# Exponentials of the last attention in two halves of 128 keys, each released by its own matmul

## Chip, cores and metric

The kernel runs on all eight cores of one Trainium2 chip. Every core holds two of the sixteen sequences of 256 tokens and computes the whole network for them; no core waits for another. The metric is the device time of the slowest core in microseconds (us).

## The reference

Four layers of attention and feed-forward network, each followed by a residual addition and a layer normalisation over 256 features. The change is in the fourth attention, the last one, which has 32 query heads of 8 dimensions over 8 key and value heads, so that four query heads share one key head:

```python
q = (hidden_states @ wq.T).reshape(b, s, N_HEADS, HEAD_DIM)
k = (hidden_states @ wk.T).reshape(b, s, N_KV, HEAD_DIM)
v = (hidden_states @ wv.T).reshape(b, s, N_KV, HEAD_DIM)
q = apply_rope(q, cos, sin)
k = apply_rope(k, cos, sin)
k = jnp.repeat(k, group, axis=2)
v = jnp.repeat(v, group, axis=2)
scores = jnp.einsum('bqhd,bkhd->bhqk', q, k) * scale
attn = jax.nn.softmax(scores, axis=-1)
out = jnp.einsum('bhqk,bkhd->bqhd', attn, v)
out = out.reshape(b, s, HIDDEN)
return out @ wo.T
```

After it come the last feed-forward network (256 to 688 to 256 features, gated by silu, weights looked up in a table of 16 values) and the store.

## The kernel before

The second and the fourth attention are both made by `heads_stage` (line 1106), with other arguments; only the fourth has `heads > kv_heads`, which is `SHARED_KEYS`. In this text the fourth is meant unless another is named.

The 64 heads of a core's two sequences are worked on two at a time, as 32 pairs. Each pair's scores are made twice by TensorE:

- `scores(p)` (line 1398) gives queries by keys, two matmuls of 512 columns into two of the eight PSUM banks. VectorE takes the maxima over the keys (L1618) and writes them into a spare column of the padded queries. The step waits for the maxima of pair p-2, whose banks it overwrites.
- When four pairs have their maxima, `turn("max")` transposes the padded queries (L1371) and ScalarE copies them out of PSUM (L1519). The same bank is used by `turn("q")`, which turns the next queries.
- `scoresT(p)` (L1422) comes six slots after `scores(p)`. It gives keys by queries, with the maximum already subtracted: for each of the two tiles of 128 keys (`t`) one matmul of 512 columns (two heads by 256 queries), into a bank of its own. Both banks together are `home_T(p)`. For the first 27 pairs this home is the same two banks 4 and 5; the last five alternate between these and two banks that `scores` has left.
- `exponentials(p)` on ScalarE (L1535) is one Exp of 128 x 1024 over both banks into one of four buffers in `probs`, and increments `probs_ready`. Before `scoresT(p)` overwrites the home, TensorE waits until `probs_ready` is p (p-1 for the last five).
- `values(n)` (L1450), sixteen small matmuls for the two pairs 2n and 2n+1, multiplies the probabilities by the values and, in a column of ones, sums them. ScalarE copies the result of four pairs (L1542), TensorE turns it back (`unstack`, L1463), and VectorE divides (L1625, L1631).

Each engine works through its own queue in program order. The order is a list of steps, one slot for each pair, from which every engine takes its part; for a slot it is: the copy and transposition of queries where due, `scores(slot)`, `turn("max")` in the second slot of each four, `scoresT(slot-6)`, a piece of work that belongs to the next stage (`beside`, here the rounding of the last network's weights, L273 on ScalarE and L278 on VectorE), `values` after every even pair, `unstack` after every fourth. So TensorE's `values(n)` stands behind `scoresT(2n+2)`.

The second attention is causal and has three further matmuls with masks; there `scores` has a second wait, on `first_tile_read`, between its matmuls (L1398 and L1376).

Of the kernel before, what the change touches and what calls it, by code (L numbers as in the profile page):

```python
# [29 lines left out]
ACT = mybir.ActivationFunctionType  # L30
AX = mybir.AxisListType

P = 128
# [12 lines left out]
def wait(eng, sem, per, b, k):  # L46


    if per * b + k > 0:
        eng.wait_ge(sem, per * b + k)  # L50
# [1052 lines left out]
PROB_PAIRS = 4  # L1103


def heads_stage(nc, m_, i, turned_x, norm, bank, handed_over, consts, heads, kv_heads, dims, scale, w, split, rope, rooms, causal=False, beside=Beside()):
# [15 lines left out]
    PAIRS = SEQS * heads // 2  # L1122
    PER_SEQ = PAIRS // SEQS
    PER_GROUP = PER_BLOCK
    GROUPS = PAIRS // PER_GROUP
    QUADS = PAIRS // 2
    OUTPUTS = QUADS // 2
    K_TURNS, Q_TURNS = KV_BLOCKS // 2, BLOCKS // 2
    K_RING = min(4, SEQS * K_TURNS)
    SHARED_KEYS = heads > kv_heads  # L1130
    spans = ((0, 0, P), (P, 0, TOK)) if causal else ((0, 0, TOK), (TOK, 0, TOK))
    spans_T = ((0, 0, TOK), (TOK, P, TOK)) if causal else ((0, 0, TOK), (TOK, 0, TOK))
    WIDTH = P + TOK if causal else 2 * TOK
# [10 lines left out]
    def kv_block(b):  # L1144

        return b * KV_BLOCKS // BLOCKS
# [11 lines left out]
    for slot in range(PAIRS + LAG + 4):  # L1158
        g, at = divmod(slot, PER_GROUP)
# [37 lines left out]
    def alone(s, kb, j):  # L1197

        return kT[:, (K_TURNS * s + kb // 2) % K_RING, kb % 2, j]
# [15 lines left out]
    first_n = SEQS * i  # L1215
# [22 lines left out]
    def home_T(p):  # L1238

        return pS[1] if p >= PAIRS_ALONE and (p - PAIRS_ALONE) % 2 == 0 else pST  # L1240
# [74 lines left out]
    def tensor(pe):  # L1315
# [88 lines left out]
        def scoresT(p):  # L1404

            s, pair = of_pair_T(p)
            if p % PER_GROUP == 0:
                pe.wait_ge(turn_copied, turn_count["max", s, pair[0][0] // 2])

            home = home_T(p)  # L1410
            if p < PAIRS_ALONE:
                wait(pe, probs_ready, 1, p, 0)
            else:
                pe.wait_ge(probs_ready, p - 1)
            if p == PAIRS_ALONE:

                pe.wait_ge(max_ready, PAIRS)
            if SHARED_KEYS:

                (b, j), _ = pair  # L1420
                for t in range(TILES):
                    last = pe.matmul(home[:, t].rearrange("p (b q) -> p b q", b=2), alone(s, kv_block(b), j)[:, t * P:(t + 1) * P],  # L1422
                                     qT[:, s, b:b + 2], start=True, stop=not causal, skip_group_check=True)
            else:
                for t, (at, start, end) in enumerate(spans_T):
                    for n, (b, j) in enumerate(pair):
                        last = pe.matmul(home[:, n, at:at + end - start], alone(s, kv_block(b), j)[:, t * P:(t + 1) * P], qT[:, s, b, start:end],
                                         start=t == 0, stop=not causal, skip_group_check=True)
            if causal:
                for n in range(2):  # L1430
                    diagonal = home[:, n, 0:3 * P].rearrange("p (b q) -> p b q", q=P)[:, 0:3:2]
                    last = add_mask(diagonal, consts["mask_kq"])
            last.then_inc(scoresT_ready, 1)

        def values(n):

            s, pair = of_pair_T(2 * n)
            four = pair + of_pair_T(2 * n + 1)[1]
            if n % 2 == 0:
                if n == 0:  # L1440
                    pe.wait_ge(v_copied, SEQS)
                wait(pe, quads_copied, 1, n // 2, 0)

            pe.wait_ge(probs_ready, 2 * n + 2)
            bank = halves(pV)
            for t, (at, start, end) in enumerate(spans_T):
                for g, (b, j) in enumerate(four):
                    weights = probs[:, (2 * n + g // 2) % PROB_PAIRS]
                    moving = weights[:, t, TOK * (g % 2):TOK * (g % 2 + 1)] if SHARED_KEYS else weights[:, g % 2, at:at + end - start]
                    last = pe.matmul(bank[QUAD * g:QUAD * (g + 1), n % 2, start:end], v[:, s, t, PER_BLOCK * kv_block(b) + j], moving,  # L1450
                                     start=n % 2 == 0 and t == 0, stop=t == TILES - 1, tile_position=(0, QUAD * g), skip_group_check=True)
            last.then_inc(values_done, 1)
# [39 lines left out]
    def scalar(act):  # L1492
        def x_split(s):
            turned_x.to_hi(act, nc, first_n - SEQS + s, X_BANKS[s])

        def values_in(s):

            if s == 0:
                act.wait_ge(set_up, 3)
            act.wait_ge(v_ready, s + 1)  # L1500
            nc.scalar.copy(v[:, s, :, :, 0:dims], halves(pV)[:, :, 0:K_COLS].rearrange("p t (h d) -> p t h d", d=dims)).then_inc(v_copied, 1)

        def split_hi(n):

            s, t = divmod(n, TILES)
            act.wait_ge(rotated_ready, n + 1)
            q = rotated[:, n % 2, 0:Q_COLS].rearrange("p (h d) -> p h d", d=dims)
            k = rotated[:, n % 2, Q_COLS:SIDES].rearrange("p (h d) -> p h d", d=dims)
            q_to = slots_of(q_pad, s, t)[:, :, 0:GUARD].rearrange("p h (n d) -> p h n d", d=dims)[:, :, 0:3:2]
            k_to = slots_of(k_pad, s, t)[:, :, 0:2 * dims].rearrange("p h (n d) -> p h n d", d=dims)  # L1510
            nc.scalar.copy(q_to, q.unsqueeze(2).to_broadcast([P, heads, 2, dims])).then_inc(hi_ready, 1)
            nc.scalar.copy(k_to, k.unsqueeze(2).to_broadcast([P, kv_heads, 2, dims])).then_inc(hi_ready, 1)

        def turn(k):

            which, s, i = k
            act.wait_ge(turned, turn_count[k])
            if which != "k":
                nc.scalar.copy(qT[:, s, 2 * i:2 * i + 2].rearrange("p b q -> p (b q)"), bank_of[k]).then_inc(turn_copied, 1)  # L1519
                return  # L1520
            if turn_count[k] == 1:
                act.wait_ge(set_up, 4)
            if K_TURNS * s + i >= K_RING:
                act.wait_ge(scoresT_ready, PER_GROUP * (K_TURNS * s + i + 1 - K_RING))
            for j in range(0, PER_BLOCK, 2):
                last = nc.scalar.copy(own_rows(s, i, j), halves(bank_of[k])[SLOT * j:SLOT * (j + 1)])
            last.then_inc(turn_copied, 1)

        def exponentials(p):

            act.wait_ge(scoresT_ready, p + 1)
            if p >= PROB_PAIRS:

                act.wait_ge(values_done, (p - PROB_PAIRS) // 2 + 1)
            nc.scalar.activation(probs[:, p % PROB_PAIRS], home_T(p)[:, :, 0:WIDTH], ACT.Exp, scale=scale).then_inc(probs_ready, 1)  # L1535

        def copy_quads(n):

            act.wait_ge(values_done, 2 * n + 2)
            if n >= 2:  # L1540
                act.wait_ge(unstacked, n - 1)
            nc.scalar.copy(stackedO[:, n % 2].rearrange("p a q -> p (a q)"), pV).then_inc(quads_copied, 1)  # L1542

        def turned_out(s):

            act.wait_ge(o_turned, s + 1)
            nc.scalar.copy(flat(oT(HI, s)), TURN_OUT[s]).then_inc(oT_hi, 1)

        def values(n):
            if n % 2 == 1:  # L1550
                copy_quads(n // 2)

        def besides(slot):
            beside.scalar(act, slot, beside_slots)

        return {"x_split": x_split, "v": values_in, "split": split_hi, "turn": turn, "scoresT": exponentials, "values": values,
                "turn_out": turned_out, "beside": besides}

    def vector(dve):
# [22 lines left out]
        def turn(k):  # L1582

            which, s, i = k
            if which != "k":
                return
            dve.wait_ge(turned, turn_count[k])
            if turn_count[k] == 1:
                dve.wait_ge(set_up, 4)
            if K_TURNS * s + i >= K_RING:  # L1590
                dve.wait_ge(scoresT_ready, PER_GROUP * (K_TURNS * s + i + 1 - K_RING))
            for j in range(1, PER_BLOCK, 2):
                last = dve.tensor_copy(own_rows(s, i, j), halves(bank_of[k])[SLOT * j:SLOT * (j + 1)])
            last.then_inc(k_copied, 1)
# [59 lines left out]
    def gpsimd(pool):  # L1654
# [21 lines left out]
        def besides(slot):  # L1676
# [1 line left out]

        return {"set_pads": set_pads, "clear": clear_others, "sides": sum_rotated, "out": measure, "beside": besides}

    leaves = {0: (oT_lo, 1), 1: (norm.z_ready, first_n + 1), 2: (max_ready, PAIRS) if causal else (probs_ready, PAIRS), 3: (o_ready, OUTPUTS) if causal else (probs_ready, PAIRS),
              4: (probs_ready, PAIRS), 5: (probs_ready, PAIRS), 6: (oT_lo, 2), 7: (norm.z_ready, first_n + 2)}
    return Stage(schedule, sync, tensor, scalar, vector, gpsimd, leaves)


# [1368 lines left out]
```

## Time and profile before

| | |
|---|---|
| median of three runs | 592.08 us (591.6 to 592.59) |
| the profiled execution | 594.87 us |
| its slowest core (4), first to last instruction | 593.1 us |
| its other cores | 583.5 to 589.5 us |
| TensorE busy on core 4 | 483.9 us (82%) |
| VectorE, ScalarE, GpSimd busy | 436.6, 295.6, 174.5 us |
| the last attention's transposed scores, first to last start, core 4 | 481.7 to 550.2 us |

The page is of the slowest core. The difference between the profiled execution's time and its span is 1.8 us, which lies outside the first and the last instruction. "Idle before" in a row is the time for which the engine stood still ahead of the instruction, with the one whose end released it. PE is TensorE, PEld its weight load, DVE VectorE, ACT ScalarE.

### The profile page before, as it was taken

What the parts mean: (1) busy time and instruction counts of PE and PEld (TensorE: products, weight loads), DVE (VectorE), ACT (ScalarE), POOL (GpSimd) and SP (SyncE); (2) the same over time, 40 slices, a digit from 0 to 9 for tenths busy, and PEclk for the clock granted to TensorE, in tenths of its full rate; (3) what the DMA queues carried; (4) which work ended last, traced back from release to release, by engine and by line L of the source; (5) the groups of instructions that cost most, each with busy time, mean ns of one, the idle gap of its engine ahead of it and who ended that gap; (6) DMA issues with size and microseconds to landing.
All of it is one profiled execution on the core that took longest, in us unless ns stands there. A gap on an engine that the chain in (4) does not pass through costs nothing.

```text
span 593.1 us, 9242 instructions; the slowest of 8 cores (583.5 to 593.1 us)
## 1 busy us (share of the span) xinstructions
PE 483.9 (82%) x3418; PEld 412.3 (70%) x3418; DVE 436.6 (74%) x783; ACT 295.6 (50%) x535; POOL 174.5 (29%) x167
## 2 busy tenths in 40 slices
PE   2797999989699987687678759798488778998894
PEld 2786999879588986565468647687477645555793
DVE  3685889998656778998937876799857776664543
ACT  2462655546245865599946721000035356676531
POOL 0121203595500373633511159137002310000101
PEclk9998999989799998879888996999699899999998
DMA  8478321000001220112102110010001100200001
GB/s 236 150 190 229 107 77 54 2 14 15 27 1 31 71 86 13 62 63 64 62 14 68 41 67 1 27 55 27 1 4 43 55 8 20 80 1 1 1 2 36
DMA packets 12428, 31.23 MB, mean 53 GB/s; under 512 B 2400, under 2 KB 4832, under 8 KB 12000
## 3 DMA queue, kind: packets, MB, share of 16 engines
q1 hardware_dynamic: 10560, 25.27, 14.6%
q0 software_dynamic: 1536, 4.72, 2.2%
q10 hardware_dynamic: 288, 0.66, 0.4%
q8 instruction: 28, 0.46, 0.3%
q14 instruction: 16, 0.13, 0.1%
HBM read 27.75 MB, written 2.88 MB: 52 GB/s over the span
## 4 chain that ended last, share of the span: by engine, by line
PE 49%; DVE 28%; ACT 9%; issue 8%; DMA 3%; POOL 2%; DVEq 0%; POOLq 0%; SPq 0%; ACTq 0%
PE banks L849 9%; DVE all_lut_buffers L563 5%; PE banks L867 4%; PE banks L2335 4%; PE banks L2366 3%; PE banks L2252 3%; ACT a_probs L1535 3%; PE banks L1450 3%; PE banks L2313 2%; PE banks L1422 2%; PE banks L1833 2%; PE banks L1398 2%; PE banks L1371 2%; DVE a_big L1998 2%; DVE all_shared L1953 2%
## 5 line engine op out<-in xcount | busy, mean ns | idle before, releaser
L584 POOL TENSOR_SCALAR all_lut_bit<-all_lut_buffers 128x384 uint8<-128x384 bf16 (+1 forms) x36 | 43.5, 1208 | 110.3 <-DVE all_lut_buffers L563 75.1
L541 ACT ACTIVATE all_lut_buffers<-all_lut_low_bit,all_lut,all_lut_steps 128x384 f32<-128x384 bf16 x96 | 66.0, 704 | 6.7 <-DVE all_lut_buffers L563 6.7
L563 DVE COPY_PREDICATED all_lut_buffers<-all_lut_bit,all_lut_buffers 128x384 f32<-128x384 uint8 x84 | 66.4, 790 | 2.7 <-ACT all_lut_buffers L541 1.5
L709 POOL TENSOR_TENSOR all_rstd<-all_mean_var,all_eps 128x2 f32<-128x2 f32 x16 | 3.3, 208 | 200.8 <-DVE all_mean_var L699 195.8
L1535 ACT ACTIVATE a_probs<-banks 128x1024 f32<-128x1024 f32 (+1 forms) x48 | 45.8, 956 | 16.0 <-PE banks L1422 12.5
L1618 DVE TENSOR_REDUCE a_q_pad<-banks 128x4 f32<-128x1024 f32 x32 | 38.7, 1222 | 13.8 <-PE banks L1398 13.7
L849 PE MATMUL banks<-all_xT,f_act 128*128 128x256 f32 x280 | 45.6, 295 | 2.5 <-DVE all_xT L759 2.5
L849 PE MATMUL banks<-all_xT,f_mul 128*128 128x256 f32 x280 | 43.6, 287 | 0.0
L849 PEld LDWEIGHTS banks<-all_xT,f_act 128*128 128x128 f32 x280 | 38.6, 196 | 3.8 <-DVE all_xT L759 3.6
L1398 PE MATMUL banks<-a_kT,a_qT 128*128 128x512 f32 x96 | 36.0, 448 | 6.4 <-DVE a_q_pad L1616 5.7
L849 PEld LDWEIGHTS banks<-all_xT,f_mul 128*128 128x128 f32 x280 | 38.6, 195 | 0.0
L867 PE MATMUL banks<-f_down,f_h 128*128 128x256 f32 (+2 forms) x184 | 30.7, 295 | 9.1 <-DVE f_h L921 9.1
L2435 ACT ACTIVATE a_probs<-banks 128x512 f32<-128x512 f32 x32 | 19.1, 596 | 37.6 <-PE banks L2319 37.5
L2335 PE MATMUL banks<-a_v,a_probs 128*128 128x130 f32 x256 | 35.9, 285 | 2.2 <-DVE a_o L2526 2.2
L2335 PEld LDWEIGHTS banks<-a_v,a_probs 128*128 128x128 f32 x256 | 33.9, 201 | 5.1 <-issue 4.4
L2252 PE MATMUL banks<-all_xT,a_q 128*128 128x256 f32 x192 | 33.0, 315 | 3.3 <-DVE a_q L278 3.2
L867 PEld LDWEIGHTS banks<-f_down,f_h 128*128 128x128 f32 (+2 forms) x184 | 24.8, 191 | 12.4 <-DVE f_h L921 11.6
L2252 PEld LDWEIGHTS banks<-all_xT,a_q 128*128 128x128 f32 x192 | 27.8, 211 | 3.9 <-DVE a_q L278 3.5
L2426 ACT ACTIVATE a_qT<-banks,a_biases 128x256 fp32r<-128x256 f32 x32 | 15.2, 474 | 28.5 <-PE banks L2252 28.5
L1859 PE MATMUL banks<-all_ident,a_big 128*128 128x128 f32 x128 | 19.2, 323 | 12.4 <-DVE a_big L1998 12.4
L2366 PE MATMUL banks<-a_out,a_oT 128*128 128x256 f32 x192 | 27.3, 292 | 2.0 <-DVE a_oT L2459 2.0
L2313 PE MATMUL banks<-a_qT,a_kT 128*128 128x256 f32 x192 | 28.7, 286 | 0.0
(230 smaller groups left out, 1236.9 us busy)
## 6 DMA issues: line engine op xcount, KB each, us to landing
all_shared<-in_a_q SPq DMA_DIRECT2D x4, 512.0 KB, 10.6
a__26112_54<-in_a_out SPq DMA_DIRECT2D x3, 512.0 KB, 12.0
all_shared<-in_f_act SPq DMA_DIRECT2D x1, 1024.0 KB, 7.4
all_shared<-in_f_mul SPq DMA_DIRECT2D x1, 1024.0 KB, 10.1
all_shared<-in_f_down SPq DMA_DIRECT2D x1, 1024.0 KB, 13.1
a__26112_54<-in_f_act SPq DMA_DIRECT2D x2, 512.0 KB, 9.4
a__26112_54<-in_f_mul SPq DMA_DIRECT2D x2, 512.0 KB, 7.7
a__26112_54<-in_f_down SPq DMA_DIRECT2D x2, 512.0 KB, 4.1
```

The lines of the kernel that those rows point to most:

```text
L541: self.nc.scalar.activation(self.leaf(c, v), self.low_bit[:, c % 2], ACT.Identity, scale=self.steps[:, v:v + 1], bias=self.lut[:, 2 * v:2 ...
L563: dve.copy_predicated(to, self.bit[:, c % 2, 3 - bit], of).then_inc(self.merged, 1)
L584: pool.tensor_scalar(to, of, self.THRESHOLDS[k], None, ALU.is_ge).then_inc(self.compared, 1)
L849: last = pe.matmul(pH(n)[:, side], weights[:, wp, c, m * P:(m + 1) * P], turned.xT[:, b, xp, c], start=side == 0 and c == 0 and (wp, xp) = ...
L867: last = pe.matmul(pD(b)[:, t], h[rows, hp, n % H_RING, t * P:(t + 1) * P], w["down"][rows, wp, m], start=m == 0 and t == 0 and (wp, hp) = ...
L1398: last = pe.matmul(of_tile(p, t), qT[:, s, b, t * P:(t + 1) * P], two_alone(s, kb, first)[:, :, start:end], start=True, stop=not causal, s ...
L1535: nc.scalar.activation(probs[:, p % PROB_PAIRS], home_T(p)[:, :, 0:WIDTH], ACT.Exp, scale=scale).then_inc(probs_ready, 1)
L1618: dve.tensor_reduce(to, pS[p % 2][:].rearrange("p t (j q) -> p t j q", j=2), AX.X, ALU.max, negate=True).then_inc(max_ready, 1)
L2252: last = pe.matmul(out, weights[:, wp, c], xT[:, par, xp, c], start=c == 0 and wp == xp == HI, stop=c == DC - 1 and wp == LO)
L2313: pe.matmul(pST[h % 2][:, t], kT[:, par, kp, t * P:(t + 1) * P], qT[:, qp, h], start=t == 0 and kp == qp == HI, stop=False, skip_group_che ...
L2335: last = pe.matmul(pV[:, t, 0:V_COLS], probs[:, h % WIDE_PROBS, kt, t * P:(t + 1) * P], v[:, par, kt], start=t == 0 and kt == 0, stop=kt = ...
L2366: last = pe.matmul(pOut[:, t], oT[:, op, h // 2 % 2, n, t * P:(t + 1) * P], w["out"][:, wp, head], start=head == 0 and t == 0 and op == wp ...
```

## The change

With `SHARED_KEYS` the exponentials of a pair become two activations of 128 x 512, one for each tile of 128 keys and so one for each bank. Each of the two matmuls of `scoresT` increments `scoresT_ready` by itself, and each activation waits for its own one. Each of the two matmuls waits for the same half of the pair before (for the last five: of the pair before that) instead of the whole. All counts of the two semaphores are doubled for the stage. The second attention is built as before, with `HALVES` at 1.

```diff
+    HALVES = 2 if SHARED_KEYS else 1
...
-            if p < PAIRS_ALONE:
-                wait(pe, probs_ready, 1, p, 0)
-            else:
-                pe.wait_ge(probs_ready, p - 1)
+            before = p if p < PAIRS_ALONE else p - 1
+            if HALVES == 1:
+                wait(pe, probs_ready, 1, before, 0)
...
                 for t in range(TILES):
-                    last = pe.matmul(home[:, t].rearrange("p (b q) -> p b q", b=2), alone(s, kv_block(b), j)[:, t * P:(t + 1) * P],
-                                     qT[:, s, b:b + 2], start=True, stop=not causal, skip_group_check=True)
+
+                    if before > 0:
+                        pe.wait_ge(probs_ready, HALVES * (before - 1) + t + 1)
+                    pe.matmul(home[:, t].rearrange("p (b q) -> p b q", b=2), alone(s, kv_block(b), j)[:, t * P:(t + 1) * P],
+                              qT[:, s, b:b + 2], start=True, stop=True, skip_group_check=True).then_inc(scoresT_ready, 1)
+                return
...
-            pe.wait_ge(probs_ready, 2 * n + 2)
+            pe.wait_ge(probs_ready, HALVES * (2 * n + 2))
...
-                act.wait_ge(scoresT_ready, PER_GROUP * (K_TURNS * s + i + 1 - K_RING))
+                act.wait_ge(scoresT_ready, HALVES * PER_GROUP * (K_TURNS * s + i + 1 - K_RING))
...
         def exponentials(p):
 
-            act.wait_ge(scoresT_ready, p + 1)
             if p >= PROB_PAIRS:
 
                 act.wait_ge(values_done, (p - PROB_PAIRS) // 2 + 1)
-            nc.scalar.activation(probs[:, p % PROB_PAIRS], home_T(p)[:, :, 0:WIDTH], ACT.Exp, scale=scale).then_inc(probs_ready, 1)
+            for half in range(HALVES):
+                act.wait_ge(scoresT_ready, HALVES * p + half + 1)
+                of = slice(half, half + 1) if HALVES == 2 else slice(0, 2)
+                nc.scalar.activation(probs[:, p % PROB_PAIRS, of], home_T(p)[:, of, 0:WIDTH], ACT.Exp, scale=scale).then_inc(probs_ready, 1)
```

The waits with which the following stage takes over the banks (`leaves`) are scaled in the same way.

## Rows read from the trace of the kernel before

**Rows 1.** The cores: first to last instruction, mean granted TensorE clock.

```profile
core 0: 584.2 us, clock 0.938
...
core 4: 593.1 us, clock 0.933
```

**Rows 2.** Busy time by stretch, core 4: PE, PEld, DVE, ACT, POOL, clock, DMA share, GB/s.

```profile
481.70:505.00 23.30, 19.36 (x127) 10.83 (x125) 14.02 (x16) 15.59 (x21) 0.00 (x0) 0.93 0.06 18
505.00:537.00 32.00, 29.60 (x218) 16.94 (x216) 21.83 (x29) 22.17 (x29) 0.00 (x0) 1.00 0.11 38
537.00:552.80 15.80, 13.31 (x126) 7.94 (x125) 7.39 (x17) 10.02 (x12) 0.90 (x2) 1.00 0.01 2
```

**Rows 3.** Line 1422 (scoresT) on core 4: durations, and what its waits were for.

```profile
L1422 PE MATMUL banks<-a_qT,a_kT x64: 389/397/501, 481.7 to 550.2; 128*128 128x512 f32 x64
its engine sat idle before it (us, times) until:
  ACT a_probs L1535: 10.1, 16
```

**Rows 4.** Timeline, the ordinary four pairs: start, length, instruction, idle before.

```profile
510.40 0.71 PE L1398 MATMUL banks<-a_kT,a_qT 128*128 128x512 f32 x2
511.01 0.70 PE L1422 MATMUL banks<-a_qT,a_kT 128*128 128x512 f32 x2
...
513.21 0.63 PE L1422 MATMUL banks<-a_qT,a_kT 128*128 128x512 f32 x2
...
513.88 1.03 ACT L1535 ACTIVATE a_probs<-banks 128x1024 f32<-128x1024 f32 x1 [0.51 <-PE banks L1422]
...
514.03 0.71 PE L1398 MATMUL banks<-a_kT,a_qT 128*128 128x512 f32 x2
...
514.96 0.73 PE L1422 MATMUL banks<-a_qT,a_kT 128*128 128x512 f32 x2 [0.21 <-ACT a_probs L1535]
...
515.62 1.07 PE L1450 MATMUL banks<-a_probs,all_shared 128*32 128x256 f32 x16
```

**Rows 5.** The page's group of the exponentials of 128 x 512, first attention.

```profile
L2435 ACT ACTIVATE a_probs<-banks 128x512 f32<-128x512 f32 x32 | 19.1, 596 | 37.6 <-PE banks L2319 37.5
```

**Rows 6.** Timeline, a cast of weights in ScalarE's queue and what follows it.

```profile
504.20 0.83 ACT L273 CAST f_act<-all_shared 128x768 fp32r<-128x768 f32 x1
504.74 0.62 PE L1422 MATMUL banks<-a_qT,a_kT 128*128 128x512 f32 x2
504.92 0.59 ACT L1542 COPY a_stackedO<-banks 128x512 f32<-128x512 f32 x1
505.40 1.03 ACT L1535 ACTIVATE a_probs<-banks 128x1024 f32<-128x1024 f32 x1
505.65 0.63 PE L1463 MATMUL banks<-all_ident,a_stackedO 128*128 128x128 f32 x4 [0.29 <-ACT a_stackedO L1542]
```

**Rows 7.** Timeline, the first three pairs.

```profile
483.02 1.02 ACT L1535 ACTIVATE a_probs<-banks 128x1024 f32<-128x1024 f32 x1
484.10 0.73 PE L1422 MATMUL banks<-a_qT,a_kT 128*128 128x512 f32 x2 [1.12 <-ACT a_probs L1535]
484.68 0.63 PE L1398 MATMUL banks<-a_kT,a_qT 128*128 128x512 f32 x2
485.95 0.74 PE L1422 MATMUL banks<-a_qT,a_kT 128*128 128x512 f32 x2 [0.65 <-ACT a_probs L1535]
```

**Rows 8.** Timeline, TensorE behind the copies of the second sequence's keys.

```profile
501.68 0.63 PE L1371 MATMUL banks<-all_ident,a_q_pad 128*128 128x128 f32 x4 [1.53 <-ACT a_kT L1526]
```

**Rows 9.** Timeline, pairs 24, 26, 29 and 31.

```profile
536.42 0.70 PE L1422 MATMUL banks<-a_qT,a_kT 128*128 128x512 f32 x2 [0.77 <-ACT a_probs L1535]
...
540.36 0.73 PE L1422 MATMUL banks<-a_qT,a_kT 128*128 128x512 f32 x2 [0.68 <-ACT a_probs L1535]
...
548.91 1.07 PE L1450 MATMUL banks<-a_probs,all_shared 128*32 128x256 f32 x16 [0.30 <-ACT a_probs L1535]
...
551.76 1.07 PE L1450 MATMUL banks<-a_probs,all_shared 128*32 128x256 f32 x16 [1.11 <-ACT a_probs L1535]
```

**Rows 10.** Timeline of the second attention: a satisfied wait ahead of the second line here.

```profile
264.90 0.28 PE L1376 MATMUL banks<-all_mask_qk,all_ident_bf 128*128 128x256 bf16 x1
264.94 0.36 PE L1398 MATMUL banks<-a_kT,a_qT 128*128 128x256 f32 x1
```

**Rows 11.** Busy time by stretch of 2 us, core 4, columns as in rows 2.

```profile
486.00:488.00 2.00, 2.00 (x18) 0.84 (x18) 1.35 (x2) 1.64 (x2) 0.00 (x0) 0.64 0.00 0
488.00:490.00 2.00, 2.00 (x13) 1.22 (x6) 1.01 (x2) 0.00 (x0) 0.00 (x0) 0.51 0.67 178
```

**Rows 12.** Line 1422 on core 0.

```profile
L1422 PE MATMUL banks<-a_qT,a_kT x64: 388/397/501, 474.4 to 541.4; 128*128 128x512 f32 x64
```

**Rows 13.** Timeline, VectorE in the ordinary four pairs.

```profile
513.41 1.23 DVE L1618 TENSOR_REDUCE a_q_pad<-banks 128x4 f32<-128x1024 f32 x1 [1.03 <-PE banks L1398]
```

More of the change, by code:

```diff
@@ L1421, in scoresT @@
                 for t in range(TILES):
-                    last = pe.matmul(home[:, t].rearrange("p (b q) -> p b q", b=2), alone(s, kv_block(b), j)[:, t * P:(t + 1) * P],
-                                     qT[:, s, b:b + 2], start=True, stop=not causal, skip_group_check=True)
[L1424 to L1428, printed above, removed]
+                    if before > 0:
[3 more added lines that the diff above has]
+                return
+            for t, (at, start, end) in enumerate(spans_T):
+                for n, (b, j) in enumerate(pair):
+                    last = pe.matmul(home[:, n, at:at + end - start], alone(s, kv_block(b), j)[:, t * P:(t + 1) * P], qT[:, s, b, start:end],
+                                     start=t == 0, stop=not causal, skip_group_check=True)
             if causal:
@@ L1590, in turn @@
             if K_TURNS * s + i >= K_RING:
-                dve.wait_ge(scoresT_ready, PER_GROUP * (K_TURNS * s + i + 1 - K_RING))
+                dve.wait_ge(scoresT_ready, HALVES * PER_GROUP * (K_TURNS * s + i + 1 - K_RING))
             for j in range(1, PER_BLOCK, 2):
@@ L1679, in gpsimd @@
         return {"set_pads": set_pads, "clear": clear_others, "sides": sum_rotated, "out": measure, "beside": besides}
-    leaves = {0: (oT_lo, 1), 1: (norm.z_ready, first_n + 1), 2: (max_ready, PAIRS) if causal else (probs_ready, PAIRS), 3: (o_ready, OUTPUTS) if causal else (probs_ready, PAIRS),
-              4: (probs_ready, PAIRS), 5: (probs_ready, PAIRS), 6: (oT_lo, 2), 7: (norm.z_ready, first_n + 2)}
+    leaves = {0: (oT_lo, 1), 1: (norm.z_ready, first_n + 1), 2: (max_ready, PAIRS) if causal else (probs_ready, HALVES * PAIRS), 3: (o_ready, OUTPUTS) if causal else (probs_ready, HALVES * PAIRS),
+              4: (probs_ready, HALVES * PAIRS), 5: (probs_ready, HALVES * PAIRS), 6: (oT_lo, 2), 7: (norm.z_ready, first_n + 2)}
     return Stage(schedule, sync, tensor, scalar, vector, gpsimd, leaves)
```

## Prediction

> **What bounds the kernel now.** I read the list of cores first: the clocks are alike and the spans differ by 9 us [rows 1], but that difference is older than the last attention, since the stretch of its transposed scores takes 68.5 us on core 4 (481.7 to 550.2) [rows 3] and 67.0 us on core 0 (474.4 to 541.4) [rows 12]. So what this stage gains on one core it gains on all. Then the busy times by stretch: TensorE is busy for 29.60 of 32.00 us in the middle of the stage, ScalarE for 22.17 and VectorE for 21.83; before and after the middle TensorE has more idle time, 3.9 of 23.3 us and 2.5 of 15.8 us [rows 2]. TensorE's queue is the bound, with pauses in it. The view of line 1422 names most of the pauses: its engine waited 10.1 us in 16 places for the exponentials [rows 3]. That figure adds the idle time of the matmuls and of their weight loads, which overlap, so it isn't what can be had; for that I went through the timeline pair by pair.
>
> **The loop that is cut.** For 27 pairs the home is one pair of banks, so that scoresT(p), exponentials(p), scoresT(p+1) form a chain. In the ordinary case [rows 4] the matmuls of pair 13 start at 513.21, the Exp at 513.88 and ends at 514.91, the matmuls of pair 14 start at 514.96, although TensorE had issued the scores at 514.03 and was free 0.47 later, at 514.50. A whole turn of the chain is thus 0.05 + 0.73 + 0.04 + 1.03, some 1.85 us, against a mean of 68.5/31 = 2.2 us for a pair: it binds only where TensorE's other work between two pairs is short.
>
> **What the change adds.** An Exp of 128 x 512 took 0.596 us in the first attention [rows 5], one of 128 x 1024 takes 1.03 us. Instructions of ScalarE that follow without a pause overlap by 0.11 us: the cast that starts at 504.20 lasts to 505.03, the copy behind it starts at 504.92; it lasts to 505.51 and the Exp starts at 505.40 [rows 6]. So two halves take 2 x 0.596 - 0.11 = 1.08 us, 0.06 more than one whole, and the first half is out after 0.60. Over 32 pairs that is 1.9 us of ScalarE, which is idle for 9.8 of 32 us [rows 2]; it costs only where TensorE waits for something that stands behind an Exp. The Trainium skill ("ScalarE: Activation LUTs", section on what a table load costs) has 186 ns + 0.833 ns per element for an ACTIVATE with immediate operands, less about 93 ns between neighbours. By that the pair costs 1.13 us for 1.04 us, 0.09 more instead of 0.06, and the sum below would be at most 0.2 us smaller.
>
> A matmul of 512 columns takes 0.39 us behind other matmuls and 0.50 us directly behind a wait, where its weight load is bare [rows 3]. A second matmul that still has to wait therefore pays up to 0.11 us once more. Whether a wait that is already satisfied costs something between the two matmuls is not visible in this stage. The nearest rows are the second attention's scores, with such a wait between two matmuls that start 0.04 us apart [rows 10]. I take nothing; the upper bound is 0.16 us each, the bare load plus the 0.05 from a semaphore to its matmul.
>
> **The sum, place by place.** In each I let the first matmul go when TensorE is free and the first half is out, the second when the second half is out or 0.22 us behind the first; the next step follows 0.33 us after a second matmul that waited.
> - Pairs 6, 14 and 22, of the kind shown. The first half of pair 13's Exp can start as soon as its own matmul is done (513.21 + 0.40, then 0.04), at 513.64, ends at 514.24, and the second runs to 514.73. So pair 14's matmuls go at 514.50 and 514.78 and `values` at 515.11, not 515.62 [rows 4]. 0.5 us each less a little: 3 x 0.48 = 1.44.
> - Pairs 4, 12, 16 and 20: scores at 510.40, free at 510.87, matmuls only at 511.01 [rows 4]. The wait of 0.14 goes: 4 x 0.17 = 0.68, with the shorter start of the matmuls.
> - Pairs 10 and 18, where a cast of 0.83 us stands in ScalarE's queue. There TensorE is held by the copy that `unstack` needs [rows 6], and that stands behind cast and Exp. The Exp before them starts earlier by half a pair, which moves the copy from 504.92 to 504.76, and the next Exp no longer holds the matmuls: 2 x 0.29 = 0.58.
> - The first three pairs [rows 7]. The table load ends at 483.0 and then it is the bare chain: 484.10 and 485.95 are waits of 1.12 and 0.65. With halves: Exp halves out at 483.62 and 484.11, matmuls 483.68 and 484.16, halves of pair 1 out at 484.82 and 485.31, scores(8) at 484.5, matmuls of pair 2 at 484.95 and 485.36, `values` at 485.7 instead of 486.61: 0.90.
> - The second sequence's keys. Their copies on ScalarE stand behind an Exp that no half of a matmul releases sooner (a copy of queries is ahead of it), and TensorE waits 1.53 us for them [rows 8]. The longer pair of halves costs 0.06 here.
> - Pair 24 and the rest [rows 9], where `scores` runs out and TensorE has little to fill in. Pair 24 (wait 0.77): 0.32. Pair 26 (0.68): its two matmuls at 539.35 and 539.84, 0.53 more. The Exp of pair 27 stands behind a copy: -0.06. `values` of 28 and 29 (at 548.91) is released by halves of which the first starts under the second matmul: 0.24. The last `values` (551.76, a wait of 1.11) ends two such steps later: 0.30. Together 1.33.
>
> 0.90 + 1.44 + 0.68 + 0.58 - 0.06 + 1.33 = 4.87 us. All of it lies on the path: `values` of the last pairs is followed by the transposition for the next network, whose start moves with it, and the last network has no transfer or other engine in front of it that was waiting. What is late next is TensorE itself. VectorE follows it: between two maxima of 1.23 us it stood idle for 1.03 us [rows 13], so its maxima come as early as the scores do.
>
> The profiled execution, 594.87 us of which 593.1 is the span, would come to about 590.0. The median of the runs shown, 592.08 us, is 2.8 lower than it, without a difference in this stage that I know of. I take the same gain off the median: **587.2 us**.
>
> **Rivals.**
> *A, the halves don't overlap.* The overlap rows have a satisfied wait between two different instructions; if the semaphore between the halves makes the second start 0.05 us after the end of the first, a pair takes 1.25 us and the second half is out 0.17 later. Where a second matmul waits for it (pairs 6, 14, 22, 10, 18, 1, 2 and the five last places, twelve in all) some 0.1 each is lost, 1.2 to 1.3 us in sum: 588.5 us. Against it: the Exp of rows 6 also has waits ahead of it and overlaps.
>
> *B, a stretch at the lower clock goes too.* On core 4 the granted clock was 0.64 and 0.51 in the two stretches from 486 to 490 us, so that most of them ran at 1.2 instead of 2.4 GHz [rows 11]. They came behind the chain of the first three pairs, in which TensorE stood still for 1.12 and 0.65 us [rows 7]. Core 0 has the same program and is 1.5 us faster in this stage [rows 3, 12]. With halves these pauses shrink to some 0.6 us, and the slow stretch may not come: 1.5 us more on the slowest core, 585.7 us. Against it: it may come all the same, or later, and the cores differ in it already. The Trainium skill ("TensorE: Matmul & The Clock Gate", section on the clock gate) has it that activity releases the throttle and idle time brings it back; by that rule this would happen on those cores that had the stretch. The trace agrees in so far as the pauses come first.
>
> *C, slower: the wait in the middle costs on every pair.* If TensorE loads the second matmul's weights only when its own wait has been passed, each of the 31 pairs with waits pays 0.11 for the bare load, 0.05 for the semaphore and perhaps another 0.04 for the increment of the first: 0.2 x 31 = 6.2 us against 4.9. The result is 593.4 us. It decides from 0.16 us per pair on. For it: 0.50 against 0.39 us [rows 3]. Against it: the pair of 0.04 us [rows 10].
>
> *D, the freed waits come back at the copies.* TensorE arrives earlier at `turn` and `unstack`, which wait for copies on ScalarE [rows 6], and those stand behind the halves in one queue. If everything from the ordinary and the cast periods returns there (1.44 + 0.68 + 0.58), 2.2 us are left: 589.9 us. Against it: the copies' own sources are matmuls that also come earlier.
>
> *E, no effect*, since the second half is the last to finish in both versions and the gain shrinks to noise.
>
> **How the numbers follow.** Forecast as summed 0.50; A 0.12; B 0.19; C 0.06; D 0.08; E 0.05. The forecast's own spread, hundredths put together over some 16 places, is 1 us either way. B sets the lower end with a little to spare, 585.2; D the upper, 590.0. Some of each case falls outside its figure, so the range holds about 0.8. A measurement of this kernel tells 0.2%, 1.2 us, from no change; faster by more than that are the forecast, A, B and D: 0.89; within it E: 0.05; slower C: 0.06.
>
> **What would show it.** Right: Line 1535 has 64 activations of about 0.60 us in this stage, pairs starting 0.49 apart; the idle time on the exponentials before line 1422 falls from 10.1 us to under 4; from the first to the last matmul of line 1422 it is about 63.9 us on a core with the slow stretch (68.5 less all of the sum but its last 0.30) and 62.4 on one without; the last network takes as long as before. Wrong: halves 0.65 apart (A); matmuls of line 1422 at 0.50 throughout, with gaps of 0.1 to 0.2 before the second (C); idle time moved to lines 1371 and 1463 (D); the stage shorter but the network behind it longer; or a gain on the other cores and none on the slowest.

## The result, and the profile after

The changed kernel has a median of 588.6 us beside 592.3 us of the kernel before; the ratio is 0.9932, with a 95% interval of 0.9909 to 0.9954. That is 4.0 us less (2.7 to 5.4), where 4.9 were forecast; 587.2 was the forecast of the median, 585.2 to 590.0 the range. One of the changed kernel's four runs (618.1 us) was in a slower state, with the cores of one die at a clock of 0.79 to 0.84; the ratio leaves it out, and the other three have a median of 588.4 us.

A median moves with the slowest core, and cores of one run differ by up to 10 us before this stage begins. So I time the stage itself in each trace: from the first matmul of `scoresT` (L1425, before L1422) to the transposition L748 that opens the last network. First the profile after, core 1, the slowest: the row of the line and that of the transposition in the timeline.

```profile
L1425 PE MATMUL banks<-a_qT,a_kT x64: 388/397/505, 480.6 to 544.3; 128*128 128x512 f32 x64
its engine sat idle before it (us, times) until:
  ACT a_probs L1540: 5.0, 13
...
546.73 0.66 PE L748 MATMUL banks<-all_ident,all_x_all 128*128 128x128 f32 x4
```

546.73 - 480.6 is 66.1 us; the other cores have 66.1 to 66.3, but for one with 67.5. The kernel before has 69.5 on four cores, as on core 0, where the transposition is at 543.92 and the first matmul at 474.4 [rows 12], and 71.0 to 71.1 on the four others:

```profile
543.92 0.66 PE L748 MATMUL banks<-all_ident,all_x_all 128*128 128x128 f32 x4
```

So the stage is 3.35 us shorter at the full clock. From L748 to the start of the last normalisation it takes 35.4 us on every core of every kernel below, as before. The idle time on exponentials went from 10.1 us in 16 places [rows 3] to 5.0 in 13.

The ordinary four pairs, in the timeline of core 1. The rows are of pairs 5 and 6, which are of the same kind as pairs 13 and 14 in [rows 4]: the matmuls at 490.60 answer to those at 513.21.

```profile
490.60 0.64 PE L1425 MATMUL banks<-a_qT,a_kT 128*128 128x512 f32 x2
...
491.09 1.09 ACT L1540 ACTIVATE a_probs<-banks 128x512 f32<-128x512 f32 x2 [0.33 <-PE banks L1425]
...
491.43 0.72 PE L1399 MATMUL banks<-a_kT,a_qT 128*128 128x512 f32 x2
...
491.98 0.75 PE L1425 MATMUL banks<-a_qT,a_kT 128*128 128x512 f32 x2
...
492.23 0.19 PEld L1425 LDWEIGHTS banks<-a_qT,a_kT 128*128 128x128 f32 x1 [0.28 <-ACT a_probs L1540]
...
492.66 0.59 PEld L1453 LDWEIGHTS banks<-a_probs,all_shared 128*32 128x32 f32 x16 [0.24 <-issue]
```

The activations begin 0.49 us after their matmuls (before 0.67), take 1.09 together, and `values` follows 2.06 us after the matmuls of the pair ahead instead of 2.41. The first matmul of pair 6 no longer waits; the second still does, and its weights are loaded only at 492.23. The first three pairs, for [rows 7]:

```profile
481.92 2.27 ACT L1540 ACTIVATE a_probs<-banks 128x512 f32<-128x512 f32 x4
482.57 0.99 PE L1425 MATMUL banks<-a_qT,a_kT 128*128 128x512 f32 x2 [0.68 <-ACT a_probs L1540]
...
483.86 0.88 PE L1425 MATMUL banks<-a_qT,a_kT 128*128 128x512 f32 x2
```

Four activations take 2.27 us. ScalarE pauses once among them, for 0.10 us ahead of pair 1, so here it is nearly the bound. The wait for the keys' copies [rows 8] is unchanged at 1.53 us:

```profile
497.69 0.63 PE L1372 MATMUL banks<-all_ident,a_q_pad 128*128 128x128 f32 x4 [1.53 <-ACT a_kT L1529]
```

And the end, for the last of [rows 9]: the last `values` still waits 1.00 us.

```profile
545.73 1.07 PE L1453 MATMUL banks<-a_probs,all_shared 128*32 128x256 f32 x16 [1.00 <-ACT a_probs L1540]
```

### The profile page after: what moved, and what is told of

It reads as the page before. It is cut to its first block, busy times and chain, and to the rows that moved or that the text cites. A ratio compares the mean times of both kernels' runs of the same rounds, so it can differ in the third digit from the quotient of the medians.

```text
span 587.0 us, 9274 instructions; the slowest of 8 cores (580.1 to 587.0 us)
## 1 busy us (share of the span) xinstructions
PE 480.6 (82%) x3418; PEld 410.8 (70%) x3418; DVE 436.5 (74%) x783; ACT 297.2 (51%) x567; POOL 174.9 (30%) x167
## 4 chain that ended last, share of the span: by engine, by line
PE 49%; DVE 26%; ACT 9%; issue 8%; DMA 4%; POOL 3%; DVEq 0%; POOLq 0%; ACTq 0%
PE banks L849 8%; DVE all_lut_buffers L563 5%; PE banks L2340 4%; PE banks L867 4%; PE banks L2371 3%; PE banks L2257 3%; PE banks L1453 3%; PE banks L2318 3%; PE banks L1399 2%; PE banks L1838 2%; PE banks L1425 2%; PE banks L1372 2%; ACT a_probs L1540 2%; DVE a_big L2003 2%; DVE all_shared L1958 2%
## 5 line engine op out<-in xcount | busy, mean ns | idle before, releaser
L541 ACT ACTIVATE all_lut_buffers<-all_lut_low_bit,all_lut,all_lut_steps 128x384 f32<-128x384 bf16 x96 | 66.1, 706 | 7.0 <-DVE all_lut_buffers L563 7.0
L563 DVE COPY_PREDICATED all_lut_buffers<-all_lut_bit,all_lut_buffers 128x384 f32<-128x384 uint8 x84 | 66.3, 789 | 2.9 <-ACT all_lut_buffers L541 1.6
L1540 ACT ACTIVATE a_probs<-banks 128x512 f32<-128x512 f32 (+1 forms) x80 | 47.9, 644 | 10.6 <-PE banks L1425 5.9
```

The source lines that it names most:

```text
L541: self.nc.scalar.activation(self.leaf(c, v), self.low_bit[:, c % 2], ACT.Identity, scale=self.steps[:, v:v + 1], bias=self.lut[:, 2 * v:2 ...
L563: dve.copy_predicated(to, self.bit[:, c % 2, 3 - bit], of).then_inc(self.merged, 1)
L1540: nc.scalar.activation(probs[:, p % PROB_PAIRS, of], home_T(p)[:, of, 0:WIDTH], ACT.Exp, scale=scale).then_inc(probs_ready, 1)
```

## Experiments

In the tables a stage time is that from the first matmul of `scoresT` to L748, at full clock and on cores with a slow stretch in the stage.

**The change again, and each part alone.** Three kernels against the change, run beside it. The split alone:

```diff
                     if before > 0:
-                        pe.wait_ge(probs_ready, HALVES * (before - 1) + t + 1)
+                        pe.wait_ge(probs_ready, HALVES * before)
...
-                act.wait_ge(scoresT_ready, HALVES * p + half + 1)
+                act.wait_ge(scoresT_ready, HALVES * (p + 1))
```

`e2_act_side` has only the first of these two edits, so that ScalarE goes by halves and TensorE by pairs; `e3_pe_side` has only the second. All three have the two waits ahead of an activation in the order of the change.

> The changed kernel once more, as the measure for the three runs beside it. I time the stage from the first matmul of scoresT to the transposition (L748) that opens the last network: 69.5 us on cores of the kernel before without a slow stretch, 71.1 on those with one; 66.2 and 67.5 in the changed kernel. Theory T (the chain through home_T is cut, 3.4 us in the stage, the rest of the gain is fewer slow stretches) expects 66.2 us again and at most two of the eight cores with a slow stretch, median 588 to 589. The rival, that the rare slow stretch was chance, expects about four of eight cores with 67.7 us.

> Only the split: two activations for each pair, but both wait for both matmuls, and both matmuls of the next pair wait for both activations. T: the chain is as before with 0.06 us more per pair, which counts only in the 16 or so places where TensorE waits for exponentials: stage 70.3 to 70.6 us, 0.8 to 1.1 more than before, median 593. The rival that ScalarE has idle time enough to hide it says 69.5; the rival that two activations don't overlap behind a wait (0.17 each) says 72.

> ScalarE's side alone: each activation is released by its own matmul, but both matmuls of the next pair wait for both activations. T: the first Exp starts 0.59 us after its matmul instead of 0.77, less 0.06 for the split: 0.12 us at each of some 16 places, stage 67.6 to 68.0 us. A rival that the gain is all on this side expects 66.2; one that it is all on TensorE's side expects no less than 69.5.

> TensorE's side alone: each matmul waits for its half of the pair before, but both activations wait for both matmuls. T: behind the last half only one matmul is left instead of two, 0.50 instead of 0.73 us, less 0.06 for the split: 0.17 us at each of some 16 places, less where a copy on ScalarE is the last to come: stage 66.9 to 67.6 us. The two sides together with the split must give the 3.4 us of the whole. The rival that the gain is all on ScalarE's side expects 69.5 or more.

| kernel | stage, full clock | with slow stretch | ratio to before (95%) |
|---|---|---|---|
| before | 69.5 | 71.1 | |
| e1, split only | 71.55 | 73.1 | 1.0022 (1.0004 to 1.0040) |
| e2, ScalarE's side | 69.05 | 70.6 | 0.9999 (0.9977 to 1.0020) |
| e3, TensorE's side | 68.85 | 70.1 | 0.9994 (0.9973 to 1.0016) |
| e0, the change | 66.2 | 67.5 | 0.9921 (0.9891 to 0.9951) |

By whole runs neither half of the idea can be told from the kernel before; together they can. The stage times, which agree within 0.2 us from core to core at the same clock, show 0.45 us less for ScalarE's side and 0.65 for TensorE's, against 3.35 for both. From the split alone, ScalarE's side gives 2.5 us, TensorE's 2.7 and both 5.35: they add up, as two links of one chain do. What doesn't fit is the split: it costs 2.05 us where I expected 0.8 to 1.1. e2 lies 1.05 to 1.45 us above what I wrote and e3 1.25 to 1.95; the surplus of the split is about 1 us of each. e0 had the slow stretch on three cores, where I had written at most two and the rival had four, so this count decides nothing. The chains of waits show the surplus. Kernel before, core 4, ahead of an Exp:

```profile
494.39 0.48 PE banks L1422 x2
494.88 0.02 issue
494.90 1.04 ACT a_probs L1535
```

The split alone, core 0, the same place:

```profile
491.21 0.48 PE banks L1425 x2
491.69 0.02 issue
491.71 0.02 ACTq L1538
491.73 0.04 issue
491.78 1.09 ACT a_probs L1540 x2
```

Between matmul and Exp there is now an instruction of ScalarE's queue, at the line of the wait on `scoresT_ready`, and a gap behind it: 0.09 us instead of 0.02. The change had moved the wait on `values_done` ahead of the wait on `scoresT_ready`. In the kernel before, the queue instruction is at the line of `values_done`. In both kernels there are 28 of them in the stage, one for each of pairs 4 to 31, and each time at the wait written second.

**The order of two waits.** Theory W: of two waits ahead of an instruction, the second written becomes an instruction of its own, and if it is also the last to come, it lies on the chain. Both kernels get this edit, e7 on the change, e8 on the split alone:

```diff
-            if p >= PROB_PAIRS:
-
-                act.wait_ge(values_done, (p - PROB_PAIRS) // 2 + 1)
             for half in range(HALVES):
                 act.wait_ge(scoresT_ready, HALVES * p + half + 1)
+                if half == 0 and p >= PROB_PAIRS:
+                    act.wait_ge(values_done, (p - PROB_PAIRS) // 2 + 1)
```

> The changed kernel with the two waits ahead of a pair's first activation in the order of the kernel before: first scoresT_ready, then values_done (the change had swapped them). Theory W: of two waits the second becomes an instruction of its own in ScalarE's queue; in the changed order that is the one that comes last, and its 0.02 us with 0.04 us behind it lie on the chain for pairs 4 to 31. Undoing it gives 0.06 us at each of some 13 to 15 places: stage (first matmul of scoresT to L748) 65.2 to 65.5 us instead of 66.2, and the idle time of 0.04 goes from the chain. The rival that the surplus of 1 us that the split alone showed is the activations' own length expects 66.2 again.

> The split alone (both activations wait for both matmuls, both matmuls for both activations) with the waits in the order of the kernel before. It measured 71.55 us in the stage with the swapped order, 2.05 more than the kernel before. W expects half of the surplus to go: 70.4 to 70.7. The rival that the two shorter activations cost it all expects 71.5.

The 28 queue instructions are now at the line of `values_done`. The split alone went from 71.55 to 70.65 us (72.2 with a slow stretch): 0.9 of the surplus is the order. Some 0.6 of it comes in steps of 0.03 to 0.07 as W has it. Another 0.3 comes at one place, pair 12: with the swapped order ScalarE stood still for 0.22 us ahead of pair 11's activations, behind a copy of queries, for which no run shows a cause. The 1.15 us that are left against the kernel before come in steps of 0.06 or 0.07 at the places that wait for an Exp, which is the longer pair of activations. The total is W's forecast, but the whole runs don't show it: the ratio to the kernel before is 1.0029 (1.0008 to 1.0051), where e1 had 1.0022. The change went from 66.2 to 65.7 us (67.0 with a slow stretch), and its ratio is 0.9929 (0.9904 to 0.9954). W expected 65.2 to 65.5. Laid over the change, e7 gains 0.05 or 0.06 us at eight places and not at 13 to 15. The others are probably places where a second half, which has one wait, comes last; I didn't follow each. Timeline of e7, core 0:

```profile
484.49 0.63 PE L1425 MATMUL banks<-a_qT,a_kT 128*128 128x512 f32 x2
...
484.92 1.09 ACT L1539 ACTIVATE a_probs<-banks 128x512 f32<-128x512 f32 x2 [0.28 <-PE banks L1425]
...
485.86 0.71 PE L1425 MATMUL banks<-a_qT,a_kT 128*128 128x512 f32 x2
...
486.50 1.07 PE L1453 MATMUL banks<-a_probs,all_shared 128*32 128x256 f32 x16
```

From matmul to Exp it is 0.43 us, where the change has 0.49.

**The first pairs, and the clock.** The change, with pairs 0 to 2 by whole pairs:

```diff
-                        pe.wait_ge(probs_ready, HALVES * (before - 1) + t + 1)
+                        pe.wait_ge(probs_ready, HALVES * before if p < 3 else HALVES * (before - 1) + t + 1)
...
-                act.wait_ge(scoresT_ready, HALVES * p + half + 1)
+                act.wait_ge(scoresT_ready, HALVES * (p + 1) if p < 3 else HALVES * p + half + 1)
```

> The changed kernel, but pairs 0 to 2 hang together by whole pairs as before (both matmuls wait for both activations and the reverse). This tells what the first pairs are worth, and whether the slow stretch hangs on the pauses there. T: 0.9 to 1.0 us more, stage 67.1 us where the clock stays up. If the slow stretch depends on these pauses, at least four of the eight cores have it, with 68.5 us or more, and the median is 1.5 to 2.5 us above that of the change, 590.5; if it doesn't, it shows on the one to three cores of eight that the changed kernel had, and the median is 589.5.

The stage took 67.15 us at full clock, 0.95 more than the change, as expected, and 68.65 on the four of eight cores with a slow stretch. The ratio to before is 0.9954 (0.9925 to 0.9982), the median 590.5. On those four cores the stretch, at a granted clock of 0.50 and so at 1.2 GHz, came 5 to 8 us behind the first matmul of `scoresT`, where it was before [rows 11]; core 0, from 478.1:

```profile
482.00:484.00 2.00, 1.51 (x10) 0.70 (x14) 0.81 (x1) 1.78 (x4) 0.00 (x0) 0.74 0.00 0
484.00:486.00 2.00, 2.00 (x14) 0.93 (x7) 1.29 (x2) 0.47 (x1) 0.00 (x0) 0.50 0.40 65
486.00:488.00 2.00, 1.80 (x12) 1.20 (x10) 1.23 (x1) 1.10 (x3) 0.00 (x0) 0.91 0.33 132
```

In the change it has never been there. (Core 7 of e0 begins the stage at 0.50, with the end of a slow stretch from the stage ahead, and takes 66.35 us; the counts leave this out.) Where it does come, it comes 17 to 21 us behind the first matmul, after the wait of 1.53 us for the keys' copies. Core 6 of the change, from 478.4; the first line holds the wait:

```profile
494.00:496.00 2.00, 0.47 (x6) 0.50 (x5) 1.38 (x2) 1.30 (x3) 0.00 (x0) 1.00 0.00 0
496.00:498.00 2.00, 2.00 (x10) 1.00 (x12) 1.16 (x1) 1.26 (x3) 0.00 (x0) 0.57 0.04 8
498.00:500.00 2.00, 2.00 (x18) 0.90 (x11) 0.90 (x2) 1.54 (x3) 0.00 (x0) 0.57 0.00 0
```

Two more profiles for the count:

> The kernel before once more, for its cores' stage times: 69.5 us without and 71.0 with a slow stretch. If the slow stretch belongs to the long pauses of the first pairs, at least four of eight cores have it again, beside four of sixteen in two profiles of the change; if it is chance, any number.

> The changed kernel a third time, for the same count: 66.2 us without and 67.5 with a slow stretch. One profile had it on one core of eight, the next on three. If the change makes it rarer, three or fewer again; if five or more, the count of the kernel before (four of eight) is nothing that the change took away.

The kernel before had slow stretches on four of eight cores again (stages of 69.5 and 71.0 to 71.1 us), three of them at the first place and one at the second; the change on one of eight, at the second place. All counts, by where the stretch came:

| kernels | cores | after the first pairs | after the keys' copies |
|---|---|---|---|
| before, twice | 16 | 7 | 1 |
| the change, three times | 24 | 0 | 5 |
| others with TensorE by whole pairs at the start (e1, e2, e4, e8) | 32 | 17 | 4 |
| others with it by halves (e3, e5, e7, e9) | 32 | 0 | 16 |

(e5 and e9 follow below.) With TensorE's waits in the first pairs halved, the stretch came there on 0 of 56 cores, against 24 of 48. It doesn't go away for good: it came at the second place on 21 of 56 cores against 5 of 48. No core had it at both, so the fair comparison is with the 24 cores that were free of the first: 5 of 24 against 21 of 56, which these counts can't tell apart. Whether the halves make the second place worse is therefore not shown. A slow stretch costs 1.5 to 1.6 us at the first place. At the second it costs 1.2 to 1.4 where TensorE goes by halves, but 1.5 to 1.6 in the kernel before and in e2.

**`values` by halves.** Its first eight matmuls need only the first 128 keys:

```diff
-            pe.wait_ge(probs_ready, HALVES * (2 * n + 2))
+            if HALVES == 1:
+                pe.wait_ge(probs_ready, 2 * n + 2)
             bank = halves(pV)
             for t, (at, start, end) in enumerate(spans_T):
+                if HALVES == 2:
+                    pe.wait_ge(probs_ready, 2 * (2 * n + 1) + t + 1)
```

> The changed kernel, and `values` too waits by halves: its eight matmuls over the first 128 keys for the first activation, the other eight for the second. In the trace of the change TensorE stood still 1.00 us before the last `values`, 0.19 and 0.25 before the two ahead of it. T: the last one starts 0.5 us earlier and ends half of that or more earlier, the one before gains 0.19: stage 65.4 to 65.8 instead of 66.2. The rival that the wait is only moved into the middle of `values`, because the second half comes 0.5 us after the first and eight matmuls take 0.5, expects the same end to within 0.1 of 66.2 minus 0.2.

The stage took 65.5 us, 0.7 less than the change; the ratio to before is 0.9934 (0.9910 to 0.9958). Core 2, the last pair:

```profile
540.47 0.73 PE L1425 MATMUL banks<-a_qT,a_kT 128*128 128x512 f32 x2
541.71 1.13 PE L1456 MATMUL banks<-a_probs,all_shared 128*32 128x256 f32 x16 [0.51 <-ACT a_probs L1543]
542.77 0.66 PE L748 MATMUL banks<-all_ident,all_x_all 128*128 128x128 f32 x4
```

The wait of 1.00 is down to 0.51, and the sixteen matmuls take 0.06 longer, so the second half was hardly waited for. The rival, a wait that only moves into the middle of `values`, had about 66.0 us and falls.

**All three.** e7 and e5 together, and a third edit of the same kind as e7 on TensorE, which at the first pair of four has two waits:

```diff
-            if p % PER_GROUP == 0:
+            if p % PER_GROUP == 0 and (HALVES == 1 or p == 0):
                 pe.wait_ge(turn_copied, turn_count["max", s, pair[0][0] // 2])
...
                         pe.wait_ge(probs_ready, HALVES * (before - 1) + t + 1)
+                        if t == 0 and p % PER_GROUP == 0:
+                            pe.wait_ge(turn_copied, turn_count["max", s, pair[0][0] // 2])
```

> A version meant to beat the change: the own-matmul wait first on ScalarE (65.7 us in the stage instead of 66.2), `values` waiting by halves (65.5 alone), and on TensorE, at the first pair of every four, the wait for the half ahead of the wait for the copied queries, so that the one that comes last is no longer the instruction of its own. If the three add up: 66.2 - 0.5 - 0.7 - up to 0.2 = 64.8 to 65.1 us where the clock stays up, 4.5 us less than the kernel before; median 587.3 to 588.5. If the second and the first gain the same time twice: 65.4.

65.0 us at full clock, 66.35 with a slow stretch (three cores), and a median of 587.6 us beside 591.7; the ratio to before is 0.9931 (0.9910 to 0.9952). 66.2 - 0.5 - 0.7 is 65.0: two edits add up and the third gave nothing that shows. By its stages it is the best version, 4.5 us under the kernel before; by whole runs it can't be told from the change, because 1.2 us is less than the intervals' width.

## Why the prediction was right, and where it was off

- *The bound and the chain*: held. TensorE's queue was late because of the chain through the two banks, and it took both sides to cut it: 3.35 us in the stage against 0.45 and 0.65 for either alone. I had not said that one side alone would be worth so little. Part of that is the order of the waits, which e2 and e3 have swapped too (0.9 us in the split alone); one side alone with the order put right was not run.
- *The sum*, 4.87 us, measured 3.35 in the stage. For each term I laid the timelines over each other: core 1 after, where the stage begins at 480.6, and core 4 before, less 2.64 us. (That is 8.84 us, by which core 4 runs behind core 0 once its slow stretch is over, less the 6.2 us by which core 1 after begins later than core 0 before; for the first three pairs core 0 itself plus 6.2.) The gain at pair 14's `values`, for example, is 515.62 - 2.64 - 511.03 = 1.95 us, of which 1.62 had been there at pair 12's.

| term | forecast | measured |
|---|---|---|
| first three pairs | 0.90 | 0.85 |
| pairs 6, 14, 22 | 1.44 | 1.01 |
| pairs 4, 12, 16, 20 | 0.68 | 0.56 |
| pairs 10 and 18, behind a cast | 0.58 | 0.24 |
| keys' copies | -0.06 | +0.02 |
| pair 24 to the end | 1.33 | 0.72 |

The measured column adds up to 3.40, the 3.35 of the stage within the rounding. In the last row pair 24 gave 0.23 of 0.32, pair 26 0.33 of 0.53, the last two `values` 0.11 each of 0.24 and 0.30; pair 27 cost the 0.06 forecast.

- The step that failed first: "the next step follows 0.33 us after a second matmul that waited". It was 0.43 us: from the weight load at 492.23 to `values` at 492.66. In the kernel before, pair 14's second matmul, which didn't wait, starts at 515.29, 0.33 ahead of `values`. I had written that a bare weight load costs up to 0.11 once more and then left it out of the sum. It is there in each of the seven places where a second matmul still waits (pairs 1, 2, 6, 14, 22, 24, 26). In pairs 1 and 2, where ScalarE is nearly the bound, all misses together are 0.05 us; in the five others it is some 0.5 us.
- The second: from the first matmul to its activation I took 0.40 + 0.04 us; it was 0.49 in the change and 0.43 in e7. The difference is the order of the waits, which the diff shows and which I didn't price. Undoing it gave 0.5 us.
- Pairs 10 and 18: I expected the next Exp to free TensorE by 0.13 there. It hadn't held TensorE: pair 10's matmuls follow those of `unstack` by 0.93 us before and after. The wait that counts is that for the copy behind the cast, and it moved by only 0.11 us, where I had 0.16. That is 0.34 us; with the two above it makes 1.3 of the 1.5 us by which the sum was too high.
- *Keys' copies*: the page names ScalarE's copies as what ended the wait, but VectorE's copies of the same keys end last (500.18 and 1.40 us, before, against TensorE's start at 501.68 in [rows 8]), so the longer pair of halves cost nothing:

```profile
500.18 1.40 DVE L1593 CAST a_kT<-banks 32x512 fp32r<-32x512 f32 x2 [0.55 <-PE banks L1371]
500.24 1.15 ACT L1526 CAST a_kT<-banks 32x512 fp32r<-32x512 f32 x2
```

- *End*: for the last `values` 0.30 was forecast and 0.11 measured. Behind a bare matmul the first activation starts 0.59 us later, not 0.44; the change, core 1:

```profile
544.00 0.73 PE L1425 MATMUL banks<-a_qT,a_kT 128*128 128x512 f32 x2
...
544.59 1.09 ACT L1540 ACTIVATE a_probs<-banks 128x512 f32<-128x512 f32 x2 [0.76 <-PE banks L1425]
```

- *An Exp pair of 1.08 us*: measured 1.09, starts 0.49 apart. The estimate of 1.13 us from the figures of the Trainium skill ("ScalarE: Activation LUTs", "What ACT_TABLE_LOAD costs") is a little more than this trace has.
- *Rival A* (no overlap across the wait between halves): fell, by the same row. *Rival C* (the wait in the middle costs on every pair): fell; where the wait is satisfied, the two matmuls take 0.63 to 0.71 us as before. *Rival D*: fell in the main; the copies came earlier with their sources, and only in the cast places some of the time did stay there, at most 0.34 us. *Rival E*: excluded by the interval.
- *Rival B* (the slow stretch goes): half right. It came at the first place on none of the 56 cores that had the shorter pauses, and at the next long pause on 21 of them. The rule of the Trainium skill ("TensorE: Matmul & The Clock Gate", the section on the clock gate), that idle time brings the throttle back, agrees in so far as a pause stands ahead of both places; 35 of the 56 cores had the same pause of 1.53 us and kept the full clock. Over all cores profiled it is 8 of 16 before and 5 of 24 in the change, 0.5 us less per core on average. With 3.35 us that makes an estimate of 3.9; the runs say 4.0. The interval of 2.7 to 5.4 holds 3.35 as well, and the time is that of the slowest core and not of the mean one, so the part of the clock in the 4.0 isn't shown. If it is there, the total came closer to the forecast than its terms did by luck: a part that I had only among the rivals made up for a part of what I had summed too high.
- *What would show it*: 64 activations of 0.60 us, 0.49 apart, as said. Idle time before the line fell to 5.0 us, not under 4; first to last matmul 63.7 us on a core without the stretch, where I had said 62.4, and 65.1 with it (I had said 63.9). Both miss by 1.2 to 1.3 us, nearly what the sum misses.

## What to carry to other kernels

A chain of two engines through one buffer can be cut by giving each half of the buffer its own semaphore step, and here it took both directions: 3.35 us, against 0.45 and 0.65 for one alone, which paid for little more than the split (in kernels with the worse order of waits; one direction alone may be worth more with the better one). Count for each half what it pays anew (here 0.06 us on ScalarE and 0.10 of a bare weight load on TensorE), and only at the places where the chain binds. Where an activation has two waits, write the one that comes last first, and look in the chain of waits for queue instructions with a small gap behind them.

## What the runs showed of the hardware

- With two waits ahead of an activation, the one written second showed as an instruction of ScalarE's queue of 0.02 us with 0.04 behind it, 28 times in the stage in either order. If it was the last to come, an Exp began 0.06 us later. Turning the order round gave 0.9 us over the stage in the split alone (0.3 of it at one place, unexplained) and 0.5 us in the change.
- A second matmul whose own wait isn't yet satisfied loads its weights only then: 0.43 us from its load to the next step's, against 0.33 as I had taken it.
- Within this stage TensorE's clock fell to 0.50 (1.2 GHz) at two places, one behind pauses of 1.1 to 1.2 and 0.5 to 0.7 us and one behind a pause of 1.5 us, on some cores and not on others under the same program, at a cost of 1.2 to 1.6 us. With the first pauses cut to 0.7 us and less it came there on 0 of 56 cores against 24 of 48, and still came at the second. Why one core has it and another not stays open here; I made no run that could tell.
